# Two float32 weight matrices are converted to bfloat16 in DRAM during the attention stage, and weight slabs get two buffers instead of three

**Profiler page.** The page is one execution under the profiler, slowest core; times in us unless marked ns, Lnnn a source line. Parts: engine busy times, 40 slices in busy tenths (PEclk is TensorE's granted clock), DMA queues, the critical chain, the costliest instruction groups (busy, mean ns, idle before and its releaser), DMA issues.

```text
span 10175.8 us, 76974 instructions; the slowest of 8 cores (9969.0 to 10175.8 us)
## 1 busy us (share of the span) xinstructions
PE 6913.7 (68%) x26556; PEld 2513.4 (25%) x26556; DVE 1530.0 (15%) x2713; ACT 1679.8 (17%) x2284; POOL 269.8 (3%) x285
## 2 busy tenths in 40 slices
PE   0268687676776767676679697996921355659698
PEld 0133232111111111111134243442311122223233
DVE  5000001332323111111000000111151111101111
ACT  2000001333333333333200000000020100000000
POOL 0001001000000000000000000000000000000000
PEclk9789898556665656666688687888965688879899
DMA  7388886221212000000162544748672222177776
GB/s 200 73 93 79 93 79 81 75 83 62 83 62 75 9 12 9 13 9 13 26 132 76 119 99 99 159 125 178 152 230 55 66 69 68 72 137 157 154 155 135
DMA packets 1325271, 932.39 MB, mean 92 GB/s; under 512 B 984553, under 2 KB 1136137, under 8 KB 1316638
## 3 DMA queue, kind: packets, MB, share of 16 engines
q0 software_dynamic: 439536, 373.59, 22.0%
q1 hardware_dynamic: 848498, 503.53, 19.3%
q10 hardware_dynamic: 36864, 50.35, 1.5%
HBM read 729.19 MB, written 234.90 MB: 95 GB/s over the span
## 4 chain that ended last, share of the span: by engine, by line
PE 48%; DMA 18%; DVE 10%; SPq 10%; ACT 6%; issue 5%; another core or an unknown queue 1%; DVEq 1%; ACTq 0%; POOL 0%; POOLq 0%
PE B2ps L256 10%; DMA Gxb<-X 7%; PE B1ps L315 6%; PE Dps L1330 5%; PE CpsAV L625 5%; PE CpsS L595 4%; PE CpsL L634 4%; PE CpsS L587 4%; DMA B1w<-wq 4%; DMA Dxb<-x 3%; PE FpsS L851 3%; PE FpsAV L802 3%; SPq L227 2%; SPq L711 2%; SPq L174 2%
## 5 line engine op out<-in xcount | busy, mean ns | idle before, releaser
L256 PE MATMUL B2ps<-B2w,B2xnT 128*128 128x512 bf16 x4096 | 1013.2, 418 | 190.8 <-DMA B2w<-WDQ 190.8
L1330 PE MATMUL Dps<-Dw,DxnT 128*128 128x512 bf16 x4096 | 1000.0, 413 | 185.6 <-DMA Dw<-wo 138.6
L256 PE MATMUL Gps<-Gw,GxnT 128*128 128x512 bf16 x4096 | 934.9, 388 | 257.6 <-DMA GxnT<-XN 183.8
L315 PE MATMUL B1ps<-B1xnT,B1w 128*128 128x512 bf16 x4096 | 929.3, 390 | 262.1 <-DMA B1xnT<-XN 136.8
L587 PE MATMUL CpsS<-Cq,kT_res 128*128 128x512 bf16 (+3 forms) x1280 | 682.0, 533 | 290.0 <-ACT Cptil L604 176.9
L604 ACT ACTIVATE Cptil<-CpsS,Chsc 128x1024 bf16<-128x1024 f32 (+7 forms) x768 | 663.8, 864 | 813.0 <-PE CpsS L595 549.8
L595 PE MATMUL CpsS<-Ckrow4h,Cprow 4*128 4x512 bf16 (+3 forms) x1280 | 676.9, 529 | 0.0
L256 PEld LDWEIGHTS B2ps<-B2w,B2xnT 128*128 128x128 bf16 x4096 | 430.6, 105 | 773.2 <-issue 608.2
L1330 PEld LDWEIGHTS Dps<-Dw,DxnT 128*128 128x128 bf16 x4096 | 425.1, 104 | 760.5 <-issue 533.4
L315 PEld LDWEIGHTS B1ps<-B1xnT,B1w 128*128 128x128 bf16 x4096 | 409.0, 100 | 782.0 <-issue 330.9
L256 PEld LDWEIGHTS Gps<-Gw,GxnT 128*128 128x128 bf16 x4096 | 397.5, 99 | 764.9 <-issue 328.0
(11 more groups left out here) (176 smaller groups left out, 3687.6 us busy)
## 6 DMA issues: line engine op xcount, KB each, us to landing
B1w<-wq POOLq DMA_DIRECT2D x64, 1024.0 KB, 16.8
B0cvt<-wqq POOLq DMA_DIRECT2D x128, 512.0 KB, 5.2
Dw<-wo POOLq DMA_DIRECT2D x16, 4096.0 KB, 32.5
Gw<-wbT POOLq DMA_DIRECT2D x16, 4096.0 KB, 32.0
Ax<-x POOLq DMA_DIRECT2D x16, 2048.0 KB, 14.0
WDQ<-B0wdq SPq DMA_DIRECT2D x128, 256.0 KB, 4.2
G<-B2ob ACTq DMA_DIRECT2D x128, 256.0 KB, 2.4
Dgb<-G SPq DMA_DIRECT2D x128, 256.0 KB, 3.6
```

The source lines that it names most:

```text
L256: p.step("tensor", lambda t, c=c, tt=tt, par=par, b=b, last=last: t.matmul(ps[b][:], xnT[:, c * TH + tt * 128: c * TH + (tt + 1) * 128], w ...
L315: p.step("tensor", lambda t, k=k, tb=tb, par=par, o=o, tw=tw: t.matmul(ps[2 * (o % 2) + tb][:, 0:tw], wsl[par][:, k * 128:(k + 1) * 128], ...
L1330: p.step("tensor", lambda t, c=c, tt=tt, par=par, b=b: t.matmul(ps[b][:], xnT[:, c * TH + tt * 128: c * TH + (tt + 1) * 128], wsl[par][:, ...
```

**Old kernel.**

- time, median of 2 runs: 10181.72 us (10054.42 to 10309.02)
- the profiled execution: its own time: 10177.43 us
- its span, slowest core (core 2): 10175.8 us
- spans of all cores: 9969.0 to 10175.8 us
- granted TensorE clock, mean of core 2: 0.762
- TensorE busy (matmul): 6913.7 us, 68%
- ScalarE, VectorE busy: 1679.8 us, 1530.0 us
- HBM read, written: 729.19 MB, 234.90 MB
- C from about 1719 to 5050 us, the last write by B0 issued at: 3295.5 us
- B2, D: about 5050 to 6257, 6257 to 7461 us
- G: about 8948 us to the end

**Reference program.**

```python
def reference(...):
    # layer 0
    xn = _layernorm(x)
    s = _L0_attn_ref(xn, Wq, Wkv, Wo)     # 32 heads, one shared k and v; ends with attn @ Wo
    g = _silu(_L0_ffn_ref(xn, weight_q, scales_and_zeros))  # int weights, dequantized
    x = x + s * g
    # layer 1
    xn = _layernorm(x)
    s = _L1_attn_ref(xn, bv_q, bv_k, bv_v)                  # sigmoid attention
    g = _silu(_L1_ffn_ref(xn, W_base, gate_W, A, B))        # xn @ W_base.T + MoE LoRA
    return x + s * g
```

**Change tried.** Two bfloat16 scratch matrices in DRAM are added. Thirty-two DRAM-to-DRAM DMAs that cast, 256 rows each, are put on GpSimd's queue behind B0's loads, two for each head once B0's groups are used up; they wait for nothing, and the barrier after C waits for them. D and G read the copies instead of the float32 inputs. The slab buffers of B2 and D go from three to two; G has two as before.

```diff
 def _phase_proj(...)
-    wsl = [... for i in range(NWB)]          # nwb=3 in B2, 2 in G
+    wsl = [... for i in range(2)]
...
-            par = osg % nwb
+            par = os % 2
...
+    dscr("WOB", [D, D], BF16)
+    dscr("WBB", [D, D], BF16)
...
+                    DCV = p.sem("DCV")
+                    cvstate = {"i": 0}
+
+                    def cv_pump():
+                        i = cvstate["i"]
+                        if i >= 32:
+                            return False
+                        cvstate["i"] += 1
+                        srcn, dstn = (("wo", "WOB") if i < 16 else ("wbT", "WBB"))
+                        r0 = (i % 16) * (D // 16)
+                        p.dma("gpsimd", lambda g, srcn=srcn, dstn=dstn, r0=r0:
+                              g.dma_start(out=dram[dstn][r0:r0 + 256, :],
+                                          in_=dram[srcn][r0:r0 + 256, :]), DCV)
+                        return True
+
+                    def full_pump():
+                        done_b0 = True
+                        if b0_group is not None:
+                            for _ in range(8):
+                                if b0_group():
+                                    done_b0 = False
+                        if done_b0:
+                            for _ in range(2):
+                                cv_pump()
...
-                                       interleave=(b0_pump if b0_group is not None
-                                                   else None))
+                                       interleave=full_pump)
...
+                    while cv_pump():
+                        pass
-                    sems = sems + [DCC] + b0sems
+                    sems = sems + [DCC, DCV] + b0sems
...
                     sems = _phase_proj_atn(p, sbl, psl, dram, T, "D", "ATN",
-                                           "wo", epi)
+                                           "WOB", epi)
...
-                    sems = _phase_proj(p, sbl, psl, dram, T, "G", "XN1", "wbT",
-                                       "out", epi, extra_mm=lora_mm, nwb=2)
+                    sems = _phase_proj(p, sbl, psl, dram, T, "G", "XN1", "WBB",
+                                       "out", epi, extra_mm=lora_mm)
...
 def _phase_proj_atn(...)
-    wsl = [... for i in range(3)]
+    wsl = [... for i in range(2)]
...
-            par = osg % 3
+            par = os % 2
```

More of the change, by code:

```diff
@@ L206, in _phase_proj @@
                 transpose_weight=False, extra_mm=None, evac_bufs=2,
-                interleave=None, nwb=3):
+                interleave=None):
     SP = p.esem["tensor"]
@@ L213, in _phase_proj @@
     DXH = p.sem(f"{tag}DXH")
-    DW = [p.sem(f"{tag}DW{i}") for i in range(nwb)]
+    DW = [p.sem(f"{tag}DW{i}") for i in range(2)]
     xnT = sb(f"{tag}xnT", [128, NCH * TH], BF16, is_transpose_dest=True)
-    NWB = nwb
     wsl = [sb(f"{tag}w{i}", [128, NCH * 512], BF16, is_transpose_dest=True)
-           for i in range(NWB)]
+           for i in range(2)]
     ps = [psa(f"{tag}ps{i}", [128, 512]) for i in range(4)]
     pe_th = 0
-    pe_os = [0, 0, 0]
+    pe_os = [0, 0]
     bank_free = [(None, 0)] * 4
@@ L269, in _phase_proj @@
         pe_th = SP.cur
-    return [DXH] + DW
+    return [DXH, DW[0], DW[1]]
 def _phase_proj_fm(p, sb, psa, dram, T, tag, src, wname, out_hbm, scale,
@@ L1301, in _phase_proj_atn @@
     DXH = p.sem(f"{tag}DXH")
-    DW = [p.sem(f"{tag}DW{i}") for i in range(3)]
+    DW = [p.sem(f"{tag}DW{i}") for i in range(2)]
     xnT = sb(f"{tag}xnT", [128, NCH * TH], BF16)
-    wsl = [sb(f"{tag}w{i}", [128, NCH * 512], BF16) for i in range(3)]
+    wsl = [sb(f"{tag}w{i}", [128, NCH * 512], BF16) for i in range(2)]
     ps = [psa(f"{tag}ps{i}", [128, 512]) for i in range(4)]
     pe_th = 0
-    pe_os = [0, 0, 0]
+    pe_os = [0, 0]
     bank_free = [(None, 0)] * 4
```

**After the run.** Run time went down by 2.1%.

The kernel became faster: its median over 12 runs is 9963.77 us, that of the kernel before over 10 runs 10172.11 us, and the ratio is 0.979 with a 95% interval of 0.9741 to 0.9839, 163 to 263 us less. The lowest runs were 9880.21 and 10054.42 us. The forecast was 10,110.

The account below looks back on a forecast made before the run. It took TensorE to bound C and D, with only idle time to regain in D and G. Its terms, +10 - 20 - 23 - 40 = -73 us, gave 10,110 us, range 9,990 to 10,230.

Parts of the forecast that it names:

- The copies fit into C; 520 us in all.: Attention stage C: the 32 casting copies run back to back while DMA engines are 0.03 busy, 520 us inside 1,750.
- The forecast's way to a slower kernel: Stage C: copies at 62 us each, 1,990 in all, barrier waits some 240 us, about 10,400; slower by over 2%: 0.08.
- I charge 10 us for disturbance in C.: Attention stage C: TensorE is the bound and waits for no transfer; the copies add 10 us.
- Two buffers in place of three cost nothing in B2.: Stage B2: no cost, since its queue already waits 417.7 us in total for TensorE to free a buffer.
- Starts of halves: 2 x 10 us in D, 23 in G.: First loads of halves: D saves 2 x 10 us by halved reads, G about 23 us by less contention.
- Between, 47 us in D and 74 in G; I take a third, 40 us, since less idle time comes with a lower clock.: Between starts of halves in D and G: epilogue and load waits of 47 and 74 us, a third regained, 40 us.
- the trade of idle time against clock: Stage D: its two halves show less idle time coming with a lower clock, so only a third, 40 us, was taken.

**Why the prediction was wrong.**

The main cause of the gain, as far as the runs show it: slab loads that occupy the DMA engines for a shorter time (19.1 us from issue to landing of a slab instead of 32.5) let the epilogue's tile loads land sooner, and the epilogue, not TensorE's rate, was what the matmuls of D (attn @ Wo) and G (xn @ W_base.T) waited for between the starts of the halves. SyncE's queue carries, for every output tile, two tile loads and a store that waits for the adds on that tile, so the next tile's loads are issued only after them; under slab loads one such round took up to 16.5 us beside about 7 us of matmuls. The number that shows it: in D the matmuls' wait for VectorE's last add, which frees a PSUM bank, fell from 96.1 to 24.0 us on a core of undisturbed clock (core 5, 0.94 in D before and 0.96 after), and came back to 102.4 us when three quarters of each bfloat16 slab were loaded a second time, which nothing reads. VectorE's wait for the tile load in front of that add went the same way, 815 to 709 and back to 839 us. With the tile loads left out of the kernel before the matmuls' wait was zero, at unchanged float32 slabs.

Point by point:

- **"The copies fit into C; 520 us in all."** The place (C, the attention of layer 0) was right, the size nearly: the DMA engines were full for about 630 us, well within the 1,750. The forecast's way to a slower kernel, copies at a quarter of the rate of the slab loads, did not happen. Its sum was slightly off besides: a copy reads 4 MB, so a quarter of that rate is 65 us a piece and 2,080 in all, not 62 and 1,990.
- **"I charge 10 us for disturbance in C."** Wrong: 64 us. The forecast asked whether TensorE waits for a transfer in C, and it does not; but VectorE does, in the last groups of the dequantization laid between the heads, and the attention's multiply stands behind them in the same queue. When the copies were made to start behind those groups' transfers, C took 3341 us instead of 3403, with about the same time of full DMA engines (616 us). The Trainium skill says in "DMA: Bandwidth & Descriptors", section "Issuing engines are not separate DMA queues", that transfers started by different engines run on the same 16 DMA engines and interleave. The trace agrees: copies from GpSimd's queue made a store from SyncE's queue, 4.7 us at the median, hold VectorE for 34 and 37 us.
- **"Two buffers in place of three cost nothing in B2."** Right there (the dequantized projection): 1080 and 1077 us. That they could gain in D was not thought of: with the copies made but unread, so float32 slabs in two buffers, D took 1122 us instead of 1145. By which way is open.
- **"Starts of halves: 2 x 10 us in D, 23 in G."** The direction was right, both sizes low: 26 us in D, 38 us in G (193.3 to 155.7). The forecast let the first load of D keep its count of pieces; in the traces GpSimd's queue moved the same 83.89 MB in D in 69,920 packets before and in 20,768 after, by estimate 4,096 and 1,024 packets a slab (16 slabs, and the same activation loads in both).
- **"Between, 47 us in D and 74 in G; I take a third, 40 us, since less idle time comes with a lower clock."** This is the step that failed. First, the 47 us were those of the slowest core, which ran D at a granted clock of 0.86, so that its slow matmuls hid the epilogue; the cores at 0.93 or 0.94 showed 82 to 98 us. Second, the trade of idle time against clock was read from two halves of that one core, and it does not hold on the others. On core 5 less idle time came with less busy time: 924.7 us busy at 0.94 before, 896.8 at 0.96 after, 889.4 at 0.96 with no bank waits at all. In place of 40 us for both stages this term came to 126 us on that core: in D 72 us of waits and 28 us of busy time, in G 22 and 4.
- **The sum.** Forecast -73 us. On undisturbed cores +64 in C, -126 in D, -68 in G and small changes elsewhere, -126 together; over all executions the undisturbed dies fell by 82 us. That this is near the forecast is luck: a loss in C that was six times the 10 us charged hid much of a gain in D and G of 194 us, more than twice the 83 us forecast.

What stays open: the slowest core, whose time is the kernel's, fell by 208 us at the median (163 to 263 by the interval), 82 to 150 of it shown on undisturbed dies. Which cores have the lower clock, and in which stage, differs from one execution to the next in both kernels (core 2 lost over 120 us in B2 before, cores 0 and 1 over 100 us in G after). A die with a core whose mean clock was below 0.776 is in all 8 listed executions of the kernel before and in 9 of 13 of the changed one; that is too few to say that the change made such losses rarer, and no run here tests it. Open too is whether the tile loads were held up in the DMA engines or in HBM, since the second load of the slabs adds to both.

**What to carry to other kernels.**

Before the profile of the slowest core is used to price idle time, compare it with a core whose clock is not lowered: a slowed TensorE hides waits that the others have (46.9 us of bank waits in D beside 82 to 98). And before a gain of one traced pair is believed, compare it with the spans of all executions (150 us here beside 82). A bulk transfer has two prices, its own wait and what it does to the short transfers beside it; where an epilogue is a serial chain of small loads and stores, the second was the larger here (72 us of bank waits and 28 us of busy time against 26 us at the starts, in D). When a burst of transfers is put into a quiet stretch, look for what short transfers are still due at its first microsecond, and let it start behind them.

**What the runs showed of the hardware that was not expected.**

- Deeper prefetch did not pay: three slab loads queued at the start of a half held the DMA share at 1.02 and let 322 matmuls through in 90 us; with two it was 0.85 and 401. The lead was gone by the end of the first half, and the whole stage took 1122 us with two and 1145 with three, by one execution each.
- A slab load that casts float32 to bfloat16 was many more packets than one that does not: in D, on core 5, GpSimd's queue moved the same 83.89 MB in 69,920 packets before and in 20,768 after.
- 128 MB of float32 were converted to bfloat16 from DRAM to DRAM in about 630 us a core with all 8 cores doing so, and TensorE's work in the meantime went on at the same rate (177 and 179 matmuls in 100 us).
- The busy time of D's 4,096 matmuls grew with the waits between them: 889 us with none for a bank, 897 with 24 us of them, 925 with 96 us and 929 with 102 us, on core 5 in four executions; the three other undisturbed cores of the kernel before with all 4,096 in the trace had 919 to 924 us at 82 to 98 us of waits.
